# One term of the scan's denominator, twelve chunks of it moved from GpSimd to VectorE

### Which function is being tuned?

```python
ek = exp(min(k, 30)); ekv = ek * v            # k = v = fside
nf, df = forward scans of ekv, ek: a = a * decay + ekv_t
nb, db = the same in reverse
euk = exp(min(u + k, 30))
num = nf + nb - ekv + euk * v
den = df + db - ek + euk
base = sigmoid(r) * (num / max(den, 1e-8))
out = base * (0.8 + 0.2 * tf)
...
x = x + L0_ffn(L0_cond(x, fside, ...))        # router, 8 experts, shared expert
x = x + L1_ffn(L1_cond(x, fside, ...))        # ternary weights, quantized activations
```

### Which lines change?

For chunks 20 to 31 the own term of the denominator is added by VectorE right after its scans, and GpSimd's call is gone. Chunks 0 to 15 stay on GpSimd and 16 to 19 on VectorE as before.

```diff
@@ GpSimd, the loop over slots
                     if n + 1 < 2 * NCH:
                         sources(n + 1)
-                    if n >= NCH + 4:
-                        denominator(n)
                     numerator(n)
                     if n + 3 < 2 * NCH:
                         k_load(n + 3)
@@ VectorE, scans(n)
                 v_.tensor_tensor_scan(both[:, 1, ::-1], d.to_broadcast([P, W]), fwd[:, 1, ::-1], 0.0,
                                       ALU.mult, ALU.add).then_inc(s_hn, 1)
-                if not NCH <= n < NCH + 4:
+                if n < NCH:
                     return
                 dve.wait_ge(s_exp, n + 1)
                 dve.wait_ge(s_hd, n + 1)
                 v_.tensor_tensor(out=h_den, in0=h_den, in1=ex[:, n % 2, 1], op=ALU.add).then_inc(s_den, 1)
```

### What does the profiler show before the change?

How to read it: one execution, slowest core, us unless ns; L and a number is a source line. 1 busy time by engine, 2 the same in 40 slices (tenths; PEclk the granted TensorE clock), 3 DMA queues, 4 the chain that set the end, 5 groups by cost and what they waited for, 6 DMA issues and landing times.

```text
span 644.6 us, 7059 instructions
## 1 busy us (share of the span) xinstructions
PE 561.0 (87%) x1751; PEld 257.6 (40%) x1762; DVE 471.6 (73%) x615; ACT 335.1 (52%) x542; POOL 351.2 (54%) x342
## 2 busy tenths in 40 slices
PE   0008999999999979898999999999999777999996
PEld 0003444444445434344444444444444333444443
DVE  5898997997966678978889988621211179999973
ACT  5264745646532134465646423244651378998862
POOL 5876674865853755777888786610104834334100
PEclk9999999999999979899999999999999988999999
DMA  6547466364401635365577875996414955666653
GB/s 232 171 139 245 159 214 214 110 218 163 131 16 66 237 138 163 109 198 158 179 196 228 274 231 150 266 317 220 134 53 71 176 89 98 139 123 133 146 107 114
DMA packets 85669, 105.14 MB, mean 163 GB/s; under 512 B 44608, under 2 KB 56512, under 8 KB 82176
## 3 DMA queue, kind: packets, MB, share of 16 engines
q1 hardware_dynamic: 59440, 67.98, 34.8%
q0 software_dynamic: 9488, 24.39, 15.7%
q10 hardware_dynamic: 16704, 12.33, 6.3%
HBM read 72.43 MB, written 22.54 MB: 147 GB/s over the span
## 4 chain that ended last, share of the span: by engine, by line
PE 64%; DVE 11%; issue 10%; POOL 8%; ACT 4%; DMA 2%; ACTq 1%; POOLq 0%; DVEq 0%
PE bank L1068 22%; PE bank L1110 11%; PE bank L1178 8%; PE bank L1144 7%; PE bank L1052 4%; PE bank L987 4%; DVE both L1232 3%; PE bank L1035 3%; PE bank L966 3%; POOL both L580 2%; DVE fwd L1211 2%; POOL slot_rows L619 2%; DVE fwd L1214 1%; POOL src L568 1%; DMA wexp<-in_expert_w_dram 1%
## 5 line engine op out<-in xcount | busy, mean ns | idle before, releaser
L1068 PE MATMUL bank<-wexp,work 128*128 x368 | 167.6, 599 | 7.3 <-issue 6.8
L1232 DVE RECIPROCAL both<-both 128x512 f32<-128x512 f32 x32 | 107.2, 3350 | 24.6 <-POOL both L580 24.6
L1068 PEld LDWEIGHTS bank<-wexp,work 128*128 128x128 f32 x368 | 68.7, 192 | 87.8 <-issue 87.8
L568 POOL TENSOR_TENSOR src<-src,kT 128x512 f32<-128x512 f32 x32 | 40.6, 1270 | 83.5 <-ACT src L708 74.7
L1110 PE MATMUL bank<-wexp,work 128*128 x184 | 82.7, 592 | 0.0
L1258 DVE SCALAR_TENSOR_TENSOR work<-work,bank 128x512 f32<-128x512 f32 x39 | 26.3, 675 | 65.8 <-ACT work L727 65.7
L1144 PE MATMUL bank<-region,wexp 128*128 128x512 bf16 x250 | 60.3, 390 | 6.0 <-ACT wexp L901 4.2
L1178 PE MATMUL bank<-region,wexp 128*128 128x512 bf16 x251 | 58.1, 383 | 1.8 <-DVE wexp L1426 1.6
L1035 PE MATMUL bank<-region,wexp 128*128 128x512 f32 x128 | 58.9, 603 | 0.0
L1052 PE MATMUL bank<-region,wexp 128*128 128x512 f32 x128 | 57.6, 593 | 0.0
L727 ACT ACTIVATE work<-bank 128x512 f32<-128x512 f32 x39 | 23.1, 593 | 57.9 <-PE bank L1068 31.3
(11 more groups left out here) (160 smaller groups left out, 962.5 us busy)
## 6 DMA issues: line engine op xcount, KB each, us to landing
wexp<-in_expert_w_dram SPq DMA_DIRECT2D x24, 1024.0 KB, 6.0
slot_rows<-work SPq DMA_DIRECT2D x24, 256.0 KB, 3.9
work<-slot_rows ACTq DMA_DIRECT2D x92, 64.0 KB, 2.4
slot_out<-work ACTq DMA_DIRECT2D x23, 256.0 KB, 3.6
kT<-in_ft_dram SPq DMA_DIRECT2D x19, 256.0 KB, 2.6
tx<-in_xt_dram SPq DMA_DIRECT2D x16, 256.0 KB, 2.8
work<-in_w1t_dram SPq DMA_DIRECT2D x16, 256.0 KB, 3.2
work<-in_w2t_dram SPq DMA_DIRECT2D x16, 256.0 KB, 3.9
```

What stands on the lines that cost most here:

```text
L568: g.tensor_tensor(out=src[:, 1], in0=src[:, 0], in1=kT[:, n % 3], op=ALU.mult).then_inc(s_pre, 1)
L1068: last = mm(ps[:, :], xeT[:, s % 2, k, :], wexp[:, bass.ds(at + (m_ * KC + k) * F, F)], start=k == 0, stop=k == KC - 1)
L1232: v_.reciprocal(h_den, h_den).then_inc(s_rec, 1)
```

### How fast was the old version?

| what | value |
|---|---|
| median of three (lowest to highest) | 647.05 us (646.23 to 647.42) |
| the profiled execution, its span | 646.32 us, 644.6 us |
| busy in the span: TensorE, VectorE, GpSimd, ScalarE | 561.0, 471.6, 351.2, 335.1 us |
| additions of the own term by GpSimd, L580 | 28, median 1.266 us |
| additions of the own term by VectorE, L1228 | 4, median 0.666 us |
| reciprocals, L1232 | 32, median 3.352 us |
| first and last own term of GpSimd in the second layer | 272.4 and 406.1 us |

### What was expected?

The prediction took TensorE to bound the expert stage. It put 0 us on the path that sets the end, with a few tenths from small waits, giving 646.8 us, range 645.2 to 648.4 us.

### Did it help?

New time over old: 0.9914, so faster.

| | before | after |
|---|---|---|
| median of 8 (lowest to highest), us | 646.93 (646.23 to 647.88) | 642.41 (638.95 to 644.15) |
| ratio, 95% interval | | 0.9914 (0.9897 to 0.9932) |
| the profiled execution, its span, us | 646.32, 644.6 | 643.17, 641.4 |
| busy: TensorE, VectorE, GpSimd, us | 561.0, 471.6, 351.2 | 561.4, 482.1, 338.5 |

Lines 1068, 1232, 1251, 1275 and 1283 of before are 1066, 1230, 1249, 1273 and 1281 of after.

The account below looks back on a forecast made before the run.

Parts of the forecast that it names:

- Nor does VectorE become the bound.: Expert stage: VectorE's work, 10.56 us a slot or 11.2 with the addition, fits TensorE's slots of about 11.2 to 12.5 us.
- the gain on the path that sets the end: Expert stage: 0 us, with a few tenths from small waits, as earlier hidden values and quotients only wait longer for TensorE.
- busy for all 12.00 us: Expert stage, 384 to 396 us: TensorE bounds it, busy 12.00 us, against VectorE's 10.75 and GpSimd's 7.87.
- Its other gaps, 6.8 us, are put down to issue and not to a value from VectorE.: TensorE in the expert stage: besides one 1.6 us idle for VectorE, its gaps of 6.8 us don't wait on VectorE.
- its road to a faster time: TensorE's issue gaps: if half of 6.8 us were waits VectorE's lead shortens, about 643.6 us; faster by over 0.2%: 0.19.
- The wait that goes, less the additions that come: 8.7 us.: VectorE, expert stage: 16.7 us of reciprocal's wait removed, twelve additions of 8.0 us added, so 8.7 us ahead.
- Overlap with GpSimd: Expert stage: VectorE's addition and GpSimd's numerator slow each other, hidden values 0.2 us late in twelve slots, 649.5 us; slower: 0.11.

### Why was the prediction wrong?

**The main cause.** In the kernel before, VectorE holds TensorE up in the expert stage, although TensorE is the busier engine: from 305 to 420 us TensorE was busy for 111.0 us and VectorE for 98.4, and TensorE idled 4.0 us, all of it behind quotients of VectorE that had come 0.4 us or less ahead of their use. Over seven kernels the stage's end follows VectorE's last quotient by 98 to 102 us while both move by 17 to 19 us; one more addition of 0.67 us a slot on VectorE, which also slowed the one behind it to 1.76 us, cost 12.6 us of kernel time. The change took a wait of VectorE's reciprocal for GpSimd out of that pace (16.7 us between 262 and 420 us; GpSimd's addition stood behind its product for the next chunk, which itself waited for ScalarE, 22.6 us in eleven waits), and its last quotient came 2.3 us sooner after that of the last chunk left as it was (142.0 against 144.3 us). TensorE turned that into 2.8 us less idle time from 305 to 420 us (4.0 to 1.2). That it was the wait is shown without any addition on VectorE: with GpSimd's addition only put ahead of its product for the next chunk the wait fell to 1.5 us and the kernel took 643.2 us, against 647.35 us for the kernel before beside it. There TensorE had no idle time left in that stretch, and TensorE set the pace.

**"Nor does VectorE become the bound."** This is the step that failed: the gain on the path that sets the end was put at 0 us, because VectorE, even with the addition, was held to fit into TensorE's slots. It set 11.2 us of VectorE's work against TensorE slots "of about 11.2 to 12.5 us" and took the long slots for TensorE's own need. TensorE's own slot is 11.17 us (eight transposes in 0.87 us and three products of 3.43 us): the slot of 12.5 us (378.37 to 390.87) had a gap of 1.06 us in it that came from VectorE being nearly late. The comparison ran against a length that VectorE itself had stretched. It also took one short slot for all: the slot read, 11.16 us long, had 0.60 us of the wait for GpSimd, while the longest such wait was 3.6 us. VectorE's period before, the waits for GpSimd included, was 11.7 us a slot over the last seven, more than TensorE's 11.17, and that should have been the comparison. So too with TensorE "busy for all 12.00 us" of one stretch: that stretch held no gap, and 305 to 420 us held five.

**"Its other gaps, 6.8 us, are put down to issue and not to a value from VectorE."** The label was read as the cause; it says only that the profile shows nothing that TensorE waited for. From 305 us on, four gaps of 3.4 us in all stood behind the transposes of a quotient that had come 0.4 us or less ahead (0.6 us or less in the kernel with the change), and ahead of a product that loads two registers first. The other three, also 3.4 us, stood ahead of the same product before 305 us, behind waits for VectorE's hidden value (1.56 us) and ScalarE's copy (0.48 us twice); the change left those as they were. With only the two loads taken ahead of the wait, all the gaps ahead of this product were gone, also for leads of 0.05 to 0.32 us, and the kernel took 641.7 us. "Issue" can be the price of a wait that ended a little earlier on the same engine. The prediction did name waits inside these gaps as its road to a faster time, with half of 6.8 us and 643.6 us; the gaps gave 2.2 us, a third, and its chance for being faster at all was 0.19. The Trainium skill, "TensorE: Matmul & The Clock Gate", in the table at its head, says that TensorE's queue is 64 deep and can pull weight loads ahead of running matmuls. No run here shows the depth, and register loads are not weight loads; that they are hidden ahead of the wait and not behind it is shown by the gaps that went.

**The wait that goes, less the additions that come: 8.7 us.** As VectorE's own gain this sum was right in direction and too large. VectorE's idle time from 269 us to its last quotient fell from 16.9 to 3.3 us; twelve additions cost 9.5 us and not 8.0, quotients 2.9 us more than before (11.9 against 9.0 us), and neighbouring records overlap by about 0.08 us, or 1.0 us in twelve. That leaves 13.6 - 9.5 - 2.9 + 1.0 = 2.2 us, where the last quotient moved by 2.3.

**Overlap with GpSimd.** The prediction held it, VectorE's addition running beside GpSimd's numerator, as a way to a slower time. It is real, and it limited the gain. One addition took 1.60 us beside two-input work of GpSimd where it takes 0.67 alone, and that work took 1.72 us in place of 1.27; another took 1.18 us, and the other ten 0.66 or 0.67. With a spare addition put back on GpSimd, for which nothing waits, the kernel took 647.0 us: the whole gain was gone, with additions and quotients 2.3 us slower and VectorE's idle time 1.5 us longer. So the shorter list of GpSimd is part of how this change, with its addition on VectorE, can gain. The Trainium skill, "GPSIMD Engine Reference", section 1, says that GpSimd shares its SBUF interfaces with VectorE and contends with VectorE instructions that have two SBUF inputs. By that rule the trace agrees: `gate_t`, which reads one of its inputs from PSUM, stayed at 0.67 to 0.69 us in the same slots.

**What the sums leave.** In the two profiled executions the stage ends 1.8 us earlier and the span is 3.2 us shorter. The 1.8 us are a sum of three: the execution with the change came to the quotient of chunk 19 1.0 us later (268.83 against 267.81 us), TensorE lost 1.0 us more on the way to 310 us, and it won back 3.9 us in the nine slots from there. On that way TensorE waited 1.60 us for ScalarE's copy where it had waited 0.48, and the next product took 5.39 us in place of 3.70, in a stretch (283 to 292 us) whose granted clock was 0.81 against 1.00 before; that these come from the change isn't shown. The other 1.4 us lie behind the stage, where nothing changed; 0.8 us of it is one batch of 16 matmuls that took 4.25 us before and 3.45 after, in a stretch whose granted clock was 0.83 before and 1.00 after. The kernels with the change and without it show 131.0 to 132.7 us for that last part in no order, so it isn't counted as an effect. The medians differ by 4.5 us, 1.4 us more than the profiled pair, and the spread of after (638.95 to 644.15) is three times that of the eight runs of before. The eighteen runs of before in the later series spread as wide (645.20 to 650.45); what makes it wide was not traced and stays open.

### What carries over to other kernels?

The busiest engine need not be the pacer. Where two engines hand work to each other in every slot, compare the whole period of the slower chain, its waits for third engines included, with what the busy engine needs by itself, and don't count slots that already hold gaps as its own need; then look how far ahead of use each handed value arrives. Take register loads, and whatever else an in-order engine must do first, ahead of the wait: here that gave 5.7 us, beside 4.5 us for moving the addition and 10.9 us for both. And try the order of instructions before the move: putting the awaited addition first on its own engine took 4.1 us off, while the moved addition overlaps with the other engine's two-input work and can cost 1.60 us in place of 0.67.

### What did the hardware show that was not expected?

A register load has no line of its own among the busy times, and two of them behind a wait cost TensorE up to 1.6 us of idle time in a slot (in the kernel before 1.06 us at 379.4 us and 1.58 us at 296.3 us; 1.32 us at 385.8 us with the second addition on VectorE). Two-input work on VectorE and GpSimd at one time slowed both: 0.67 to as much as 1.76 us for an addition on VectorE, 1.27 to 1.72 us for two-input work on GpSimd, and a quotient of 0.67 us once took 2.36.
